# Attention with a top-32 search, then a routed expert layer: one step of queries moved to the end, transposes in one pass, expert steps placed anew

### Which function is being tuned?

```python
sa, ca, ga, sb, cb, gb = (silu(c) @ wmod)          # one row of each for a batch row; ga, gb kept away from 0
h = layernorm(x) * (1 + ca) + sa
# attention, 16 heads of 8, causal, and only the 32 best keys of each query count
scores = q @ k.T / sqrt(8); scores[key > query] = -inf
vals, idx = top_k(scores, 32)                      # all else is -inf
x = x + ga * (softmax(masked) @ v) @ Wo.T + bo     # bo is inside the ga product
h = layernorm(x) * (1 + cb) + sb
# 8 experts of width 176, the best 2 of each token, and a shared one
rw = top2 of softmax(h @ gate_w.T) + gate_b
x = x + gb * (sum_e rw[e] * (silu((h@w1+b1)*(h@w3+b3)) @ w2 + b2) + shared(h))
```

### Which lines change?

The fourth step (queries 96 to 127, n = 112 and 128) is taken out of its turn and made the last; steps 4 to 15 each stand one turn earlier. The last chunk so holds tokens 416 to 511 and 96 to 127, and its load and its store take two transfers each. Where n is no multiple of 128 the last key block is transposed and multiplied at its true width, and the zero fill of E1 and WORK on GpSimd is gone, with its semaphore. The pass of E1 through the identity, which opens the accumulation that WORK is then subtracted in, is issued as a transpose. The tables of slots, of chunk work and of the work beside the search have new entries; of the 48 expert slots 9 instead of 8 stand after the last step, and 3 instead of 4 of them ahead of the last tile's product.

```diff
+LATE_STEP = 3
+ORDER = tuple(x for x in range(STEPS) if x != LATE_STEP) + (LATE_STEP,)
 def tile_of(s, k):
-    j = (TILES // NG) * s + k // NG
+    j = (TILES // NG) * ORDER[s] + k // NG
     return j, k % NG, QL * (j + 1)
+def key_blocks(n):
+    return [(c, min(P, n - P * c)) for c in range(-(-n // P))]
...
-SLOTS_IN = {7: (0, 0, 1, 0), 8: (2, 0, 1, 1), 9: (2, 0, 1, 1), 10: (2, 1, 1, 1), 11: (1, 0, 0, 3), 12: (2, 2, 1, 1),
-            13: (2, 1, 1, 1), 14: (1, 2, 0, 4), 15: (1, 1, 0, 2)}
-SLOTS_LATE = (2, 2, 0, 1, 3, 0, 0, 0)
+SLOTS_IN = {7: (0, 0, 0, 2), 8: (1, 1, 0, 1), 9: (1, 0, 2, 2), 10: (2, 0, 1, 2), 11: (0, 0, 0, 4), 12: (2, 2, 0, 2), 13: (1, 2, 0, 1), 14: (0, 1, 0, 6), 15: (1, 1, 0, 1)}
+SLOTS_LATE = (2, 0, 1, 2, 0, 2, 1, 1)
...
-CHUNK_WORK = {(5, 3): ("project", 0), (6, 1): ("root", 0), (6, 3): ("norm", 0), (7, 0): ("router", 0),
-              (9, 1): ("project", 1), (9, 3): ("root", 1), (10, 3): ("norm", 1), (11, 1): ("router", 1),
-              (13, 1): ("project", 2), (13, 3): ("root", 2), (14, 0): ("norm", 2), (14, 1): ("router", 2)}
+CHUNK_WORK = {(5, 3): ('project', 0), (6, 1): ('root', 0), (6, 3): ('norm', 0), (7, 0): ('router', 0), (9, 1): ('project', 1), (9, 3): ('root', 1), (10, 2): ('norm', 1), (10, 3): ('router', 1), (13, 1): ('project', 2), (13, 2): ('root', 2), (14, 0): ('norm', 2), (14, 1): ('router', 2)}
-BESIDE = {1: ((4, "inputs", 0),), 6: ((22, "norm", 0), (31, "scale", 0)), 7: ((12, "logits", 0), (14, "route", 0)), 9: ((17, "norm", 1),),
-          10: ((25, "scale", 1),), 11: ((5, "logits", 1), (16, "route", 1), (28, "finish", 0)),
-          13: ((29, "norm", 2),), 14: ((6, "scale", 2), (11, "logits", 2), (15, "route", 2), (30, "finish", 1))}
+BESIDE = {1: ((4, 'inputs', 0),), 6: ((21, 'norm', 0),), 7: ((0, 'scale', 0), (13, 'logits', 0), (18, 'route', 0)), 9: ((23, 'norm', 1),), 10: ((16, 'scale', 1),), 11: ((8, 'logits', 1), (17, 'route', 1)), 12: ((4, 'finish', 0),), 13: ((26, 'norm', 2),), 14: ((3, 'scale', 2), (11, 'logits', 2), (13, 'route', 2), (27, 'finish', 1))}
...
-            for buffer in (E1, WORK):
-                for h in range(DEEP):
-                    pool.memset(buffer[:, h, :, 0:P], 0.0).then_inc(s["zeroed"], 1)
...
-                if st == 0:
-                    for buffer in (E1, WORK):
-                        for h in range(DEEP):
-                            pool.memset(buffer[:, h, :, P:N], 0.0).then_inc(s["zeroed"], 1)
...
-                for c in range(-(-tile_of(st, k)[2] // P)):
-                    block = slice(P * c, P * c + P)
+                for c, m in key_blocks(tile_of(st, k)[2]):
+                    block, keys = slice(P * c, P * c + P), slice(P * c, P * c + m)
                     if whole:
-                        ins = pe.transpose(pT[:, H % 2, block], E1[:, st % DEEP, k, block], ident[:, :])
+                        ins = pe.transpose(pT[0:m, H % 2, block], E1[:, st % DEEP, k, keys], ident[:, :])
                     else:
-                        pe.matmul(pT[:, H % 2, block], E1[:, st % DEEP, k, block], ident[:, :], start=c == 0, stop=False)
+                        pe.matmul(pT[0:m, H % 2, block], E1[:, st % DEEP, k, keys], ident[:, :], start=c == 0, stop=False,
+                                  is_transpose=True)
...
-                        ins = pe.matmul(pT[:, H % 2, block], WORK[:, st % DEEP, k, block], minus_ident[:, :], start=False,
-                                        stop=c == blocks - 1)
+                        ins = pe.matmul(pT[0:m, H % 2, block], WORK[:, st % DEEP, k, keys], minus_ident[:, :], start=False,
+                                        stop=c == 0)
...
-                    ins = pe.matmul(pO[:, VW * k:VW * k + VW], PT[:, H % 2, P * c:P * c + P], VX[:, c, k % NG, :],
-                                    start=c == 0, stop=c == blocks - 1)
+                    ins = pe.matmul(pO[:, VW * k:VW * k + VW], PT[0:m, H % 2, P * c:P * c + P], VX[0:m, c, k % NG, :],
+                                    start=c == 0, stop=c == len(blocks) - 1)
```

More of the change, by code:

```diff
@@ L306, in build_program @@
             wo_ready w2_ready xres_ready
-            stat1 rstd1 rstd2 ln1 xT_full hT_done k_full q_full v_full keys_zeroed k_evac q_evac v_evac qb_first qb_rest zeroed
+            stat1 rstd1 rstd2 ln1 xT_full hT_done k_full q_full v_full keys_zeroed k_evac q_evac v_evac qb_first qb_rest
             scores scopied search nmax e1_done e2_done p_done  pt_full pt_evac pv_done o_evac rsum_done rown_done
@@ L318, in build_program, with token_runs @@
         late_names = ("gwT", "sel", "b2", "w1", "w3", "w2")
-        def tokens(d, c):
-            a, w = CHUNKS[c]
-            return d[a:a + w, :]
+        def token_runs(c):
+            runs = []
+            for x in range(FIRST_STEP[c], END_STEP[c] + 1):
+                at, token = STEP_QUERIES * (x - FIRST_STEP[c]), STEP_QUERIES * ORDER[x]
+                if runs and runs[-1][1] + runs[-1][2] == token:
+                    runs[-1][2] += STEP_QUERIES
+                else:
+                    runs.append([at, token, STEP_QUERIES])
+            return runs
+        n_runs = sum(len(token_runs(c)) for c in range(NC_))
         def load(eng, name, sem):
@@ L337, in _ @@
             for c in range(NC_):
-                sp.dma_start(xres[0:CHUNKS[c][1], c, :], tokens(x_d, c)).then_inc(s["xres_loaded"], 16)
+                for at, token, w in token_runs(c):
+                    sp.dma_start(xres[at:at + w, c, :], x_d[token:token + w, :]).then_inc(s["xres_loaded"], 16)
             for name in late_names:
@@ L342, in _ @@
                 sp.wait_ge(s["fin_done"], c + 1)
-                sp.dma_start(tokens(out_d, c), osum[0:CHUNKS[c][1], c, :]).then_inc(s["stored"], 16)
-            sp.wait_ge(s["stored"], 16 * NC_)
+                for at, token, w in token_runs(c):
+                    sp.dma_start(out_d[token:token + w, :], osum[at:at + w, c, :]).then_inc(s["stored"], 16)
+            sp.wait_ge(s["stored"], 16 * n_runs)
         n_first, n_second, n_late = 16 * len(first_names), 16 * len(second_names), 16 * len(late_names)
@@ L426, in scale_attention @@
                 pool.tensor_tensor(woT_ga[:, :], W["woT"][:, :], gates[:, 0, :], ALU.mult).then_inc(s["wo_ready"], 1)
-                pool.wait_ge(s["xres_loaded"], 16 * NC_)
+                pool.wait_ge(s["xres_loaded"], 16 * n_runs)
                 pool.wait_ge(s["gate_step"], 1)
@@ L516, in _ @@
                         inverse_root(i)
-                if st == 0:
-                    for buffer in (E1, WORK):
-                        for h in range(DEEP):
-                            pool.memset(buffer[:, h, :, P:N], 0.0).then_inc(s["zeroed"], 1)
-                elif st == 1:
+                if st == 1:
                     spread(2 * BLOCKS, 3 * BLOCKS)
@@ L553, in search @@
                                 after(dve, s["pt_full"], TILES * (st - DEEP + 1))
-                                dve.wait_ge(s["zeroed"], 2 * DEEP if st < FIRST_STEP[1] else 4 * DEEP)
                             dve.wait_ge(s["search"], search_count(st, r, False, k))
@@ L793, in exp_all @@
                 act.wait_ge(s["nmax"], pair + 1)
[L794 to L797, removed]
                 after(act, s["pt_full"], TILES * (st - DEEP + 1))
@@ L1037, in rest_transposed @@
                     pe.wait_ge(s["e2_done"], selected_count(st - 1) + k + 1)
-                    blocks = -(-tile_of(st, k)[2] // P)
-                    for c in range(blocks):
-                        block = slice(P * c, P * c + P)
-                        ins = pe.matmul(pT[:, H % 2, block], WORK[:, st % DEEP, k, block], minus_ident[:, :], start=False,
-                                        stop=c == blocks - 1)
+                    for c, m in reversed(key_blocks(tile_of(st, k)[2])):
+                        block, keys = slice(P * c, P * c + P), slice(P * c, P * c + m)
+                        ins = pe.matmul(pT[0:m, H % 2, block], WORK[:, st % DEEP, k, keys], minus_ident[:, :], start=False,
+                                        stop=c == 0)
                     ins.then_inc(s["pt_full"], 1)
@@ L1047, in products @@
                 st, k = H // TILES, H % TILES
-                blocks = -(-tile_of(st, k)[2] // P)
+                blocks = key_blocks(tile_of(st, k)[2])
                 pe.wait_ge(s["pt_evac"], H + 1)
@@ L1051, in products @@
                     after(pe, s["o_evac"], st)
-                for c in range(blocks):
-                    ins = pe.matmul(pO[:, VW * k:VW * k + VW], PT[:, H % 2, P * c:P * c + P], VX[:, c, k % NG, :],
-                                    start=c == 0, stop=c == blocks - 1)
+                for c, m in blocks:
+                    ins = pe.matmul(pO[:, VW * k:VW * k + VW], PT[0:m, H % 2, P * c:P * c + P], VX[0:m, c, k % NG, :],
+                                    start=c == 0, stop=c == len(blocks) - 1)
                 ins.then_inc(s["pv_done"], 1)
@@ L1188, in _ @@
             pe.wait_ge(s["scopied"], TILES * AHEAD)
```

(1 more changed line is left out.)

### Where does the old version spend its time?

One profiled execution on the slowest core, in us unless ns is written; L12 is line 12 of the kernel. 1 busy time (PEld: TensorE's weight loads), 2 busy tenths in 40 slices (PEclk: granted clock), 3 DMA queues, 4 the chain that ended last, 5 costly groups with the idle time before them and its releaser, 6 DMA issues. The chain is left out here.

```text
span 261.6 us, 5793 instructions; the slowest of 8 cores (256.9 to 261.6 us)
## 1 busy us (share of the span) xinstructions
PE 245.6 (94%) x1756; PEld 213.4 (82%) x1756; DVE 213.2 (82%) x867; ACT 165.4 (63%) x515; POOL 129.2 (49%) x257
## 2 busy tenths in 40 slices
PE   5998999898899899999999999999998999998896
PEld 4986888787788778888788787888996999996785
DVE  3489999999599993999999999996699998003583
ACT  2246877746867783787765978737647766552560
POOL 2522999913305493493802867724704747276000
PEclk9999999999999999999999999999999799999999
DMA  5780000000000000000000000000000000000000
GB/s 135 181 285 3 1 1 4 0 4 1 0 3 1 3 0 1 3 0 3 1 1 13 1 0 4 0 3 0 1 3 10 1 4 0 3 0 1 13 0 10
DMA packets 3636, 4.54 MB, mean 17 GB/s; under 512 B 643, under 2 KB 3213, under 8 KB 3606
## 3 DMA queue, kind: packets, MB, share of 16 engines
q1 hardware_dynamic: 3174, 3.87, 5.3%
q10 hardware_dynamic: 432, 0.31, 0.6%
HBM read 3.92 MB, written 0.26 MB: 16 GB/s over the span
## 5 line engine op out<-in xcount | busy, mean ns | idle before, releaser
L556 DVE MATCH_REPLACE8 WORK<-TOPV,WORK 128x48 f32<-128x48 f32 (+29 forms) x180 | 76.8, 434 | 0.0
L548 DVE MAX8 TOPV<-WORK 128x8 f32<-128x48 f32 (+29 forms) x180 | 71.1, 438 | 0.0
L1053 PE MATMUL pO<-VX,PT 128*128 128x128 f32 x320 | 47.8, 281 | 0.6
L475 POOL TENSOR_TENSOR fu<-fa,fc 128x128 f32<-128x128 f32 x39 | 17.8, 456 | 57.0 <-ACT fc L885 45.5
L1011 PE MATMUL pS<-KT,QB 128*128 128x128 f32 (+24 forms) x116 | 39.7, 424 | 5.5 <-ACT S L783 4.3
L1053 PEld LDWEIGHTS pO<-VX,PT 128*128 128x128 f32 x320 | 41.8, 196 | 1.7 <-ACT PT L818 1.6
L818 ACT ACTIVATE PT<-pT 128x128 f32<-128x128 f32 (+3 forms) x64 | 27.8, 435 | 20.9 <-PE pT L1041 20.4
L1029 PE MATMUL pT<-w_ident,E 128*128 128x128 f32 x244 | 38.5, 289 | 0.0
L1029 PEld LDWEIGHTS pT<-w_ident,E 128*128 128x128 f32 x244 | 31.0, 192 | 6.9 <-issue 5.2
L1041 PE MATMUL pT<-minus_ident,WORK 128*128 128x128 f32 x244 | 35.6, 277 | 0.0
L1041 PEld LDWEIGHTS pT<-minus_ident,WORK 128*128 128x128 f32 x244 | 31.2, 192 | 0.2
(11 more groups left out here) (172 smaller groups left out, 456.9 us busy)
## 6 DMA issues: line engine op xcount, KB each, us to landing
w_w<-in_w SPq DMA_DIRECT2D x3, 832.0 KB
w_wmod_cols<-in_wmod_cols ACTq DMA_DIRECT2D x2, 128.0 KB, 4.7
xres<-in_x SPq DMA_DIRECT2D x4, 64.0 KB, 2.7
out<-osum SPq DMA_DIRECT2D x4, 64.0 KB, 1.6
xin<-in_x SPq DMA_DIRECT2D x1, 192.0 KB, 4.5
w_wmod_rows<-in_wmod_rows SPq DMA_DIRECT2D x1, 128.0 KB
xin<-in_x SPq DMA_DIRECT2D x1, 64.0 KB, 2.5
w_ident<-in_ident SPq DMA_DIRECT2D x1, 64.0 KB, 4.5
```

What stands on the lines that cost most here:

```text
L548: dve.max(TOPV[:, slot, k, 8 * r:8 * r + 8], src[:, slot, k, 0:n]).then_inc(s["search"], 1)
L556: dve.match_replace(out=WORK[:, slot, k, 0:n], in_to_replace=TOPV[:, slot, k, 8 * r:8 * r + 8], in_values=src[:, slot, k, 0:n], imm_value= ...
L1053: ins = pe.matmul(pO[:, VW * k:VW * k + VW], PT[:, H % 2, P * c:P * c + P], VX[:, c, k % NG, :], start=c == 0, stop=c == blocks - 1)
```

### How long did it take before?

| | us |
|---|---|
| median of 3 runs (261.82 to 263.36) | 262.22 |
| the profiled execution | 263.4 |
| its slowest core's span | 261.6 |
| TensorE busy | 245.6 (94%) |
| VectorE busy | 213.2 (82%) |
| ScalarE busy | 165.4 (63%) |
| GpSimd busy | 129.2 (49%) |
| last VectorE search operation ends | 221.7 |
| next VectorE operation, the last step's row sums, begins | 236.4 |

### Faster or slower?

New time over old: 1.0615, so slower.

The changed kernel takes 277.95 us (median of 4 runs, 277.71 to 279.6), the kernel before 262.12 us beside it: a ratio of 1.0615, 95% interval 1.0553 to 1.0678. It is some 16 us slower. Ratios and intervals here leave out executions in which the cores of one die ran over 1% longer at a lower clock, so they can differ a little from the quotient of the medians.

A forecast was written before the change was run, and what follows sets the result against it. VectorE and TensorE were taken to be near their limit together until the search ends at 221.7 us, with TensorE's backlog after it. 262.2 - 5.5 - 3 + 0.7 = 254.4; predicted 254.0 us, between 247.5 and 259.5.

The forecast's parts named there:

- TensorE is relieved of some 14 us, of which the search gains 5 to 6.: Search: first pass falls from 244 to 122 instructions, relieving TensorE some 14 us; search ends 5 to 6 us earlier.
- 3 us off the 14.8 after the search.: After the search: shorter last tiles save TensorE some 4.5 us; VectorE's 14.8 us wait for row sums shrinks 3 us.
- The expert layer at the end stays; 0.7 us more.: Last chunk's expert layer, from 236.4 us: unchanged; one late slot and second store add up to 1 us, 0.7 summed.
- The way to the other side: Short last search hides less TensorE work, new positions add 5 us VectorE wait, longer expert drain: 265 us; slower 0.06.

### Why was the prediction wrong?

The prediction said 254.0 us (247.5 to 259.5), from a sum of 254.4; the kernel took 277.95 us, against 262.12 us before.

**The main cause: last key blocks of 64 keys or fewer.** The prediction had no term for the new widths at all; it counted instructions, and these stay the same. The trace of the changed kernel with its steps in natural order shows the price: two transposes and a product took 1.76 us with last blocks of 64 keys (in the transposes) and 48 (in the product), and 1.14 us with last blocks of 96, at the same full clock and with the same ten instructions. Put alone into the kernel that already had the one-pass transposes, the true widths moved it from 251.7 to 271.3 us. With them taken out of the changed kernel, and only the zero fill that full blocks need put back, it went from 278.0 to 261.1 us. Half of that price is TensorE's pace: on a core that kept its clock they cost 10.5 us (258.2 against 247.7 us). The other half is the clock: on two of eight cores it stood at half from 27 to 42 us although the engine was busy all that time (3.00 of 3 us in each window).

The pace could have been read before. The matmuls of 9 rows in the expert layer of the kernel before took 321 ns on average, against 288 and 275 for the two groups of full ones ahead of them:

```profile
L1106 PE MATMUL F<-rwT,w_sel 9*128 9x128 f32 x78 | 18.8, 321 | 0.0
```

On core 1, between 55 and 190 us, each of them and each matmul behind them starts 0.19 to 0.22 us after the one before, where full ones mostly start 0.11 us apart.

The Trainium skill says in "TensorEngine Tiling (Array Packing)", under Key Properties, that changing the tiling mode drains TensorE. The traces agree with it only in part: going to a block of 64 rows or fewer and leaving it costs some 0.1 us each, and a block of 96 costs nothing, but the second pass on the same short block starts just as late (0.21 instead of 0.11 us), where nothing changes. Why it does stays open.

**The second cause: the order of the steps made a new wait.** The prediction took the move of queries 96 to 127 as a matter of the end alone. The fourth step then needs the spread queries of the second quarter one step earlier, TensorE waits 2.88 us for GpSimd at 21 to 24 us, and the clock falls to half on all eight cores. With the wait filled with matmuls that do nothing, the changed kernel took 8.2 us less (269.7 us). The two causes overlap: with full blocks and the wait left in, the clock came back within some 5 us, and with the short blocks it stayed down for over 20 us on seven of eight cores.

**"TensorE is relieved of some 14 us, of which the search gains 5 to 6."** For the one-pass transposes the mechanism was right and the gain too small: the one-pass transposes alone brought the kernel before to 251.7 us, 10.2 us less, and VectorE's waits for the chunk work from two of 4.0 and 5.0 us down to one of 2.4 us. On core 1 the search ended at 219.3 us before and at 210.8 us with them, 8.5 us earlier. In the changed kernel the short blocks and the lower clock took that relief back: the search of core 1 ended at 224.5 us; on the core that lost least of its clock, in stretches at full clock, VectorE waited 3.2, 0.9, 1.6, 2.2, 3.6, 1.6 and 1.1 us for the chunk work. With the wait filled and full blocks it ended at 210.6 us (core 6), as with the transposes alone.

**"3 us off the 14.8 after the search."** That step failed, and in its sign. With short blocks and new tables, VectorE waited 10.5 us after the search with the steps in natural order and 13.2 us with the step moved, at full clock both; the two searches ended within 0.2 us of each other. So the move cost 2.7 us there, and 3.3 us in the span of core 1 (262.3 against 259.0 us). On a core with full clock VectorE waited 13.2 us after the search in the changed kernel and 13.1 us in the one before. The last tiles are short, but TensorE reaches them late: on that core the search of the changed kernel ended at 224.5 us, and the last product of the 512-key step began at 228.3 us. What was taken off the last step stands in the queue of the step before. And an exposed queue pays for a lower clock: with the wait filled and full blocks, 13.2 us on a core at full clock and 19.0 us on one where the clock fell between 195 and 225 us. With one-pass transposes alone the clock fell too, from 180 to 200 us on some cores, but under a search that ran on at 10.00 of 10 us busy; there VectorE waited 13.6 to 15.3 us after the search instead of 11.8, and those cores took 1 to 3 us more than the others.

**"The expert layer at the end stays; 0.7 us more."** From the last row sums to the last addition it was 22.9 us before (236.42 to 259.32) and 24.6 us after (237.73 to 262.36, on a core at full clock there), so 1.7 us, the projection's wait having grown from 1.66 to 2.88 us, with more late slots between.

**The way to the other side** was named as longer waits beside the search by the new positions, 265 us. The waits came, but with the full blocks back and the new positions kept none over 0.3 us was left between the fourth step and 189 us. The positions alone did not make them.

**The parts added up.** Core 1 had nearly its full clock (0.996 or more) in the profiled execution of all of these: 257.6 us before, 247.7 with the one-pass transposes, 258.2 with the true widths added, 259.0 with the new tables as well and without the zero fill, 262.3 with the step moved and the wait filled. The changed kernel itself, with the early clock loss, has 265.0 us on that core and up to 275.9 us on the cores that lost more of the clock.

Order and tables together leave the kernel at 261.1 us even with full blocks and the wait filled, where the one-pass transposes alone gave 251.7 us. At full clock the searches of the two end together (210.6 and 210.8 us); the wait after it is 1.4 us longer (13.2 against 11.8 us) and the drain 1.7 us. The rest lies with the clock on the cores that lost it, 5.8 us in the wait after the search.

What stays open is why the clock falls late. Between 180 and 230 us it fell to half for some 7 to 14 us on one to five cores of each of the seven kernels with one-pass transposes that were profiled. In the kernel before it did so on one core, for some 3 us, and on none of the changed kernel with its first pass as matmuls again. Whether the transposes themselves do it, or the lighter load that they leave, no run separates.

### What carries over to other kernels?

Before cutting a matmul to its true size, look at what stands beside it: a few short blocks among full ones can cost more than the padding, even where the instruction count stays the same. When work is reordered to shorten the end, follow the moved items' inputs as well, and ask whether the engine that has to drain the work was waiting for it or was behind. And put the parts of a change in one at a time: here one line was worth 10 us, and the rest hid it.

### What did the runs show of the hardware?

- Each pass of the product on a block of 16 to 64 keys (as rows), and the one behind it, started 0.20 to 0.22 us after the one before; on full blocks and on those of 80 to 112 keys it was 0.11 us. In the transposes (keys as stationary columns) of the tile shown with 64 keys it was 0.16 to 0.21 us from the first short pass on. Two transposes and a product, ten instructions, took 1.76 us with last blocks of 64 and 48 keys and 1.14 us with blocks of 96.
- The granted clock can stay at half over 20 us in which TensorE is busy in every window (3.00 of 3 us); with full blocks it came back within some 5 us of the same wait. It went from full to half after an idle 2.88 us on all eight cores. With short blocks it did so after 1.20 us on two of eight, where with full blocks the same 1.20 us left it at full on all; that the idle time is what lowered it there is not shown.
- A transpose in an accumulation took one instruction where the matmul took two (244 became 122), 10.2 us for the kernel. The Trainium skill says in "TensorE: Matmul & The Clock Gate", Part 4, that a transpose does not count as TensorE being busy in the way a matmul does for its clock. In the kernel with these transposes alone the clock was 1.00 from 60 to 180 us on all cores, and between 184 and 200 us it fell to half on three of eight; that agrees with the page but does not show it, as the engine also had less to do.
